# A mixture-of-experts kernel: short last expert tiles in two column groups, and expert weights split in two tiles from six slots

## The diff under test

For each expert the routing now also works out full_end, the tile at which its full tiles end: one less than the expert's end where it has more than three tiles and its last holds at most 64 rows. Such a last tile runs half_step: gate and up alternate matmul by matmul with 64 columns of rows each, gate into partitions 0 to 63 of psG, up into partitions 64 to 127 of psU, behind the transposes of the previous tile's activations. VectorE reads the 64 rows from there. Three further weight slots are added (stage_more); chunks are loaded two experts ahead and cut three in each of an expert's first two tiles. The count of down products is shifted by one.

```diff
+        few = sb("few", [E, 2], F32)
...
+            pe.matmul(psE[0:1, HALF:HALF + E], ncol[:, 0:1], upto[:], start=True, stop=False)
+            pe.matmul(psE[0:1, HALF:HALF + E], few[:, 0:1], ident[0:E, 0:E], start=False, stop=True)
...
+            link(z, dve.scalar_tensor_tensor(out=few[:, 0:1], in0=ncol[:, 2:3], scalar=float(P), in1=ncol[:, 3:4],
+                                             op0=ALU.mult, op1=ALU.subtract))
+            link(z, dve.tensor_scalar(few[:, 0:1], few[:, 0:1], float(P // 2), -1.0, ALU.is_ge, ALU.mult))
+            link(z, dve.tensor_scalar(few[:, 1:2], ncol[:, 2:3], float(MIN_TILES), None, ALU.is_gt))
+            link(z, dve.tensor_tensor(few[:, 0:1], few[:, 0:1], few[:, 1:2], ALU.mult))
...
+            link(z, dve.tensor_copy(full_end[0:1, 0:E], psE[0:1, HALF:HALF + E]))
...
-    CUT = [[0, 1], [2, 3], [4, 5]]
-    LOAD = [[3, 4], [5, 6], [7, 8]]
-    assert NCHUNK == 6 and len(CUT) == MIN_TILES
+    CUT = [[0, 1, 2], [3, 4, 5]]
+    assert NCHUNK == 2 * RING and len(CUT) < MIN_TILES
...
+        stage_more = sb("stage_more", [P, NCHUNK - RING, CHUNK], F32)
...
+        def slot(c):
+            return stage[:, c, :] if c < RING else stage_more[:, c - RING, :]
+
+        def load_chunk(act, e, c):
+
+            w = w_dram[c // PER_W]
+            n = CHUNK // w.shape[3]
+            k0 = c % PER_W * n
+            done = s_stage[c] if c < RING else s_more[c - RING]
+            act.dma_start(slot(c).rearrange("p (k n) -> p k n", k=n),
+                          w[at(nc, e, E - 1), :, k0:k0 + n, :].rearrange("o p k n -> (o p) k n")).then_inc(done, 16)
+
+        def cut_hi(act, e, par, c):
+
+            if c < RING:
+                act.wait_ge(s_stage[c], 16 * e + 32)
+            else:
+                act.wait_ge(s_more[c - RING], 16 * e)
+            act.activation(W[:, par, HI, c * CHUNK:(c + 1) * CHUNK], slot(c), ACT.Copy, scale=S_W).then_inc(s_whi, 1)
+
+        def cut_lo(dve, e, par, c):
+
+            dve.wait_ge(s_whi, NCHUNK * e + c + 1)
+            dve.scalar_tensor_tensor(out=W[:, par, LO, c * CHUNK:(c + 1) * CHUNK], in0=slot(c), scalar=S_W,
...
-                act.wait_ge(s_Y, i + 1)
+                act.wait_ge(s_Y, i + 2)
                 act.activation(y[:], psY[:], ACT.Copy, scale=idxs[:, 2:3].bitcast(F32)).then_inc(s_y0, 1)
 
             act.sem_inc(s_y0, 1)
+            for c in range(RING, NCHUNK):
+                load_chunk(act, 1, c)
...
                 def loads():
-                    if j == MIN_TILES - 1:
-                        alone(act, s_y, t0 + 1, s_past)
-                        load_bias(act, e + 1, 1 - par)
-                    for c in LOAD[j]:
-                        def load(c=c):
-                            alone(act, s_wlo, NCHUNK * e + NCHUNK + c - RING + 1, s_past)
-                            load_chunk(act, e + 1, c)
-                        if c < NCHUNK or par == 1:
-                            load()
-                        else:
-                            guarded(act, later, load)
+                    for c in CUT[j]:
+                        alone(act, s_wlo, NCHUNK * e + NCHUNK + c + 1, s_past)
+                        load_chunk(act, e + 2, c)
+
+                def next_bias():
+                    alone(act, s_y, t0 + 1, s_past)
+                    load_bias(act, e + 1, 1 - par)
...
+                    guarded(act, more, lambda: cut_one(2))
                 guarded(act, prev_guard, lambda: weigh_y(i - 1))
                 if j is not None:
-                    guarded(act, more, loads)
+                    guarded(act, later, loads)
+                if j == len(CUT) - 1:
+                    guarded(act, more, next_bias)
...
+            def step(i, e, par, j, more, prev_guard, rows=P):
+
+                up_at = P - rows
                 if j == 0:
                     dve.wait_ge(s_bias, 48 * e + 48)
                 dve.wait_ge(s_G, i + 1)
-                dve.scalar_tensor_tensor(out=gt[:], in0=psG[:], scalar=1.0 / (S_ROWS * S_W), in1=bias[:, par, 0:I],
-                                         op0=ALU.mult, op1=ALU.add).then_inc(s_gread, 1)
+                dve.scalar_tensor_tensor(out=gt[0:rows, :], in0=psG[0:rows, :], scalar=1.0 / (S_ROWS * S_W),
+                                         in1=bias[0:rows, par, 0:I], op0=ALU.mult, op1=ALU.add).then_inc(s_gread, 1)
...
-                dve.scalar_tensor_tensor(out=up[:], in0=psU[:], scalar=1.0 / (S_ROWS * S_W), in1=bias[:, par, I:2 * I],
-                                         op0=ALU.mult, op1=ALU.add).then_inc(s_uread, 1)
+                dve.scalar_tensor_tensor(out=up[0:rows, :], in0=psU[up_at:up_at + rows, :], scalar=1.0 / (S_ROWS * S_W),
+                                         in1=bias[0:rows, par, I:2 * I], op0=ALU.mult, op1=ALU.add).then_inc(s_uread, 1)
...
+                    guarded(dve, more, lambda: cut_lo(dve, e + 1, 1 - par, CUT[j][2]))
                 guarded(dve, prev_guard, lambda: finish_y(i - 1, 1 - par if j == 0 else par))
...
+                    t0, tf, t1 = start_of(dve, e), full_end_of(dve, e), start_of(dve, e + 1)
+                    for j in range(len(CUT)):
                         step(t0 + j, e, par, j, pair < PAIRS - 1 if par else None, pair > 0 if par == 0 and j == 0 else None)
-                    with dve.If(t1 > t0 + MIN_TILES):
-                        with dve.Fori(t0 + MIN_TILES, t1) as i:
-                            step(i, e, par, None, None, None)
+                    with dve.Fori(t0 + len(CUT), tf) as i:
+                        step(i, e, par, None, None, None)
+                    with dve.If(t1 > tf):
+                        step(tf, e, par, None, None, None, rows=P // 2)
...
+            def half_step(i, par):
+
+                pe.wait_ge(s_xTev, i + 1)
+                pe.wait_ge(s_gread, i)
+                pe.wait_ge(s_uread, i)
+                transpose_act(i - 1)
+                rows = P // 2
+                for k in range(KH):
+                    for n, (a, c) in enumerate(PASSES):
+                        flags = dict(start=k == 0 and n == 0, stop=k == KH - 1 and n == 2)
+                        gate = pe.matmul(psG[0:rows, :], xT[:, k, 0:rows, a], weights(par, c, k * I, I), **flags)
+                        up_ = pe.matmul(psU[rows:P, :], xT[:, k, 0:rows, a], weights(par, c, KH * I + k * I, I), **flags)
+                gate.then_inc(s_G, 1)
+                up_.then_inc(s_U, 1)
+                pe.wait_ge(s_xg, 16 * i + 32)
+                transpose_rows()
+                down(i - 1, par)
+
+            pe.sem_inc(s_Y, 1)
             pe.wait_ge(s_xg, 16)
             transpose_rows()
             with pe.Fori(0, PAIRS) as pair:
                 for par in range(2):
                     e = pair * 2 + par
-                    t0, t1 = start_of(pe, e), start_of(pe, e + 1)
+                    t0, tf, t1 = start_of(pe, e), full_end_of(pe, e), start_of(pe, e + 1)
                     step(t0, e, par, True, pair > 0 if par == 0 else None)
-                    with pe.Fori(t0 + 1, t1) as i:
+                    with pe.Fori(t0 + 1, tf) as i:
                         step(i, e, par, False, None)
+                    with pe.If(t1 > tf):
+                        half_step(tf, par)
             tt = start_of(pe, E)
             transpose_act(tt - 1)
             down(tt - 1, 1)
```

More of the change, by code:

```diff
@@ L96, in xattn_moe_kernel @@
         tile_start = whole.enter_context(nc.sbuf_tensor("tile_start", [1, 64], I32))
+        full_end = whole.enter_context(nc.sbuf_tensor("full_end", [1, 64], I32))
         slot_row = whole.enter_context(nc.sbuf_tensor("slot_row", [1, MAXT], I32))
@@ L138, in attention_and_routing @@
     x_rows, acc_rows, xn_rows, slots = g["x_rows"], g["acc_rows"], g["xn_rows"], g["slots"]
-    ident, tile_start, slot_row = g["ident"], g["tile_start"], g["slot_row"]
+    ident, tile_start, slot_row, full_end = g["ident"], g["tile_start"], g["slot_row"], g["full_end"]
     ctx_in, acc, xn_tab = g["ctx_in"], g["acc"], g["xn_tab"]
@@ L939, in experts @@
     slots, xn_tab, acc = g["slots"], g["xn_tab"], g["acc"]
-    ident, tile_start, slot_row = g["ident"], g["tile_start"], g["slot_row"]
+    ident, tile_start, slot_row, full_end = g["ident"], g["tile_start"], g["slot_row"], g["full_end"]
     W, stage, s_whi, s_wlo = g["W"], g["stage"], g["s_whi"], g["s_wlo"]
-    load_chunk, cut_hi, cut_lo = g["load_chunk"], g["cut_hi"], g["cut_lo"]
+    s_stage, w_dram = g["s_stage"], g["w_dram"]
     PAIRS = E // 2
     PER_W = NCHUNK // 3
-    CUT = [[0, 1], [2, 3], [4, 5]]
-    LOAD = [[3, 4], [5, 6], [7, 8]]
-    assert NCHUNK == 6 and len(CUT) == MIN_TILES
+    CUT = [[0, 1, 2], [3, 4, 5]]
+    assert NCHUNK == 2 * RING and len(CUT) < MIN_TILES
     with ExitStack() as ctx:
@@ L983, in experts @@
         s_bias = sem("bias_in")
+        s_more = [sem(f"chunk_in{r}") for r in range(RING, NCHUNK)]
         s_idxs = sem("scatter_idx_in")
@@ L1006, in experts, with full_end_of @@
```

(37 more changed lines are left out.)

## What the kernel has to compute

```python
logits = x @ gate_w.T + gate_b                       # x: 4096 rows, 1024 wide; 32 experts
topk_logits, topk_idx = jax.lax.top_k(logits, 4)
topk_weight = jax.nn.softmax(topk_logits, axis=-1)
xt, group_sizes = ...                                # 16384 rows sorted by expert
gate = jax.lax.ragged_dot(xt, w_gate, group_sizes) + b_gate[gid]   # 1024 -> 512
up = jax.lax.ragged_dot(xt, w_up, group_sizes) + b_up[gid]         # 1024 -> 512
gate = jnp.minimum(gate, 7.0)
up = jnp.clip(up, -7.0, 7.0)
activated = (up + 1.0) * gate * jax.nn.sigmoid(1.702 * gate)
outs = jax.lax.ragged_dot(activated, w_down, group_sizes) + b_down[gid]   # 512 -> 1024
y = jnp.sum(outs * topk_weight, ...)                 # over the four experts of a row
```

## The kernel as it stood

| what | value |
|---|---|
| median of 3 runs | 3167.7 us (3167.55 to 3170.44) |
| profiled execution, its own time | 3168.07 us |
| its span in the profile | 3166.0 us |
| TensorE matmuls busy | 3023.1 us, 95% of the span |
| VectorE / ScalarE / GpSimd busy | 1710.9 / 1187.7 / 562.4 us |
| DMA | 501.36 MB, mean 158 GB/s |
| mean granted TensorE clock | 0.984 |

### One profiled run, no edit

How to read it: one execution, slowest core, us unless ns; L and a number is a source line. 1 busy time by engine, 2 the same in 40 slices (tenths; PEclk the granted TensorE clock), 3 DMA queues, 4 the chain that set the end, 5 groups by cost and what they waited for, 6 DMA issues and landing times.

```text
span 3166.0 us, 44613 instructions
## 1 busy us (share of the span) xinstructions
PE 3023.1 (95%) x14944; PEld 1547.1 (49%) x14945; DVE 1710.9 (54%) x2851; ACT 1187.7 (38%) x1235; POOL 562.4 (18%) x502
## 2 busy tenths in 40 slices
PE   6798988979999999999999999999999999999997
PEld 2354544544454454455445445445455544544543
DVE  3687878664454544555544545555454544554532
ACT  2342423223343434344443434444343433442422
POOL 1022323331111111111111111111111111111111
PEclk8899999989999999999999999999999999999999
DMA  6766656555554555656555656665556555565432
GB/s 191 176 176 184 176 145 182 159 167 161 158 153 113 163 151 154 196 159 179 171 141 153 195 146 190 183 186 152 155 161 191 153 155 157 153 180 132 116 64 60
DMA packets 343541, 501.36 MB, mean 158 GB/s; under 512 B 190881, under 2 KB 190881, under 8 KB 343234
## 3 DMA queue, kind: packets, MB, share of 16 engines
q10 hardware_dynamic: 94576, 225.46, 21.5%
q0 software_dynamic: 45856, 152.33, 21.3%
q1 hardware_dynamic: 203058, 122.94, 14.7%
HBM read 354.64 MB, written 112.46 MB: 148 GB/s over the span
## 4 chain that ended last, share of the span: by engine, by line
PE 75%; DMA 1%; issue 0%; ACT 0%; DVE 0%; SPq 0%; POOL 0%; ACTq 0%; POOLq 0%
PE psG L1226 23%; PE psU L1226 23%; PE psY L1248 23%; PE psX L1232 4%; PE psA L1239 2%; DMA acc<-y,idxs 0%; DMA idxs<-slots 0%; DMA stage<-in_L_ffn_w_gate 0%; ACT xT L1092 0%; DVE y L1171 0%; ACT y L1103 0%; POOL acc L1083 0%; SPq L1019 0%; ACTq L1016 0%; SPq L1020 0%
## 5 line engine op out<-in xcount | busy, mean ns | idle before, releaser
L1226 PE MATMUL psG<-W,xT 128*128 128x512 f16 x3456 | 770.8, 379 | 2.9 <-ACT xT L1092 2.8
L1248 PE MATMUL psY<-W,aT 128*128 128x512 f16 x3456 | 769.4, 379 | 1.5 <-ACT aT L1096 1.4
L1226 PE MATMUL psU<-W,xT 128*128 128x512 f16 x3456 | 769.4, 379 | 0.0
L1226 PEld LDWEIGHTS psG<-W,xT 128*128 128x128 f16 x3456 | 338.1, 98 | 412.3 <-issue 3.9
L1248 PEld LDWEIGHTS psY<-W,aT 128*128 128x128 f16 x3456 | 338.0, 98 | 377.3 <-ACT aT L1096 1.9
L1226 PEld LDWEIGHTS psU<-W,xT 128*128 128x128 f16 x3456 | 338.1, 98 | 375.7
L127 DVE SCALAR_TENSOR_TENSOR W<-stage,W 128x2048 f16<-128x2048 f32 x192 | 438.6, 2284 | 6.9 <-ACT W L122 6.7
L1171 DVE SCALAR_TENSOR_TENSOR y<-bias,idxs,y 128x1024 f32<-128x1024 f32 x143 | 183.7, 1285 | 462.3 <-ACT y L1103 462.3
L1059 POOL DMA_INDIRECT acc<-y,idxs x143 | 224.9, 1573 | 1006.4 <-DVE y L1171 966.9
L122 ACT ACTIVATE W<-stage 128x2048 f16<-128x2048 f32 x192 | 365.9, 1905 | 51.0 <-issue 38.2
L651 PE MATMUL psM<-W,XT 128*128 128x512 f16 x1392 | 355.9, 379 | 8.6 <-DVE xr L896 8.6
(11 more groups left out here) (140 smaller groups left out, 2180.8 us busy)
## 6 DMA issues: line engine op xcount, KB each, us to landing
stage<-in_L_ffn_w_down ACTq DMA_DIRECT2D x62, 1024.0 KB, 6.3
stage<-in_L_ffn_w_up ACTq DMA_DIRECT2D x61, 1024.0 KB, 7.4
stage<-in_L_ffn_w_gate ACTq DMA_DIRECT2D x60, 1024.0 KB, 9.5
stage<-in_x SPq DMA_DIRECT2D x32, 512.0 KB, 5.3
xr<-in_x SPq DMA_DIRECT2D x32, 512.0 KB, 4.6
acc<-xr SPq DMA_DIRECT2D x32, 512.0 KB, 3.9
xn_tab<-x2h SPq DMA_DIRECT2D x32, 512.0 KB, 3.0
bias<-in_L_ffn_b_down ACTq DMA_DIRECT2D x32, 512.0 KB, 7.1
```

The source lines that it names most:

```text
L1226: op = pe.matmul(ps[:], xT[:, k, :, a], weights(par, c, offset + k * I, I), start=k == 0 and n == 0, stop=k == KH - 1 and n == 2)
L1248: op = pe.matmul(psY[:, h * HALF:(h + 1) * HALF], aT[:, k, :, a], weights(par, c, 2 * KH * I + k * H + h * HALF, HALF), start=k == 0 and n ...
```

## Forecast, written ahead of the run

The prediction took TensorE's matmuls to bound the expert stage: 3168 us less 55 us from 15 half tiles plus 3 us for routing and first loads gave 3116 us, range 3092 to 3146.

## Timing with the edit

Change in run time: -1.7%.

| | before | after |
|---|---|---|
| median | 3168.56 us (4 runs, 3167.55 to 3170.44) | 3115.04 us (4 runs, 3113.77 to 3119.14) |
| span of the profiled execution | 3166.0 us | 3113.9 us |
| TensorE matmuls busy | 3023.1 us | 2948.7 us |
| granted clock | 0.984 | 0.984 |
| TensorE waits for the transposed activations (psY behind aT) | 1.4 us, 1 time | 23.5 us, 17 times |

The ratio is 0.9834, 95% interval 0.9822 to 0.9846: 1.7% faster, 53.5 us. The span fell by 52.1 us.

What follows compares the result with a forecast made beforehand.

Steps and rivals of the forecast that it cites:

- The main cause: Gate and up in a half tile: if the two column groups stream at once, one product is saved, 5.2 us.
- TensorE bounds the stage: Expert stage: TensorE's matmuls fill the tile loop back to back, one tile in 16.85 us; other engines wait for it.
- The number of half tiles: Experts' last tiles: 16 tiles' worth of padding in 32 last tiles, so an estimated 15 become half tiles.
- 1.5 us given back in each: Half tile's down product: waits about 1.5 us, as ScalarE evacuates the previous tile's transposed activations only behind this tile's sigmoid.
- 3.7 us saved per half tile: Each half tile: what is left of the saved product after the wait, 3.7 us x 15 = 55 us.
- 3 us for the extra routing and the first loads: Extra routing arithmetic and three more first weight loads: an estimated cost of 3 us.
- Three weight cuts in a tile fit into ScalarE's time: ScalarE in a tile: a third cut adds an estimated 1.9 us, where it sits idle 4.9 us ahead of a sigmoid.
- three weight loads bunched in a tile lengthen: Second limit, the row buffer's round: three weight loads bunched in one tile make it longer; no separate size given.
- the round of the row buffer: Index load, weighting, bias, scatter: about 16.2 us where it catches up; a half tile of 13 us makes it lag 3 us.
- only a little: Row buffer's lag: with a slack of some 8 us, only a little of it was expected to reach TensorE.
- the forecast's slack of some 8 us: Row buffer's round: some 8 us of slack to absorb its lag before TensorE has to wait.
- The other side: Half tiles: column groups do not overlap, 10.4 us of matmuls stay, 1.5 us wait added, 3194 us; chance of slower 0.17.

## Afterwards

### Why the prediction was right, and where it missed

The forecast was 3116 us (3092 to 3146); measured 3115.04 us, from 3168.56. The mechanism was right in its main steps; that the two numbers lie within 1 us owes something to errors that cancelled.

**The main cause.** In the last tile of an expert with at most 64 rows, gate and up run in two column groups at once. In 16 such tiles 24 pairs of matmuls take 5.31 us, where gate and up took 10.36 us one after the other (2 x 5.18). With both products in the same group, and VectorE reading the up product there, the kernel took 3195.1 us instead of 3115.0, 5.0 us more for each of the 16. The Trainium skill, TensorEngine Tiling (Array Packing), section Key Properties, states that different tiles can load weights and multiply in parallel, and its section Theoretical Speedup gives up to 2 for a small dimension of at most 64; the trace agrees with a factor of 10.48 / 5.31 = 1.97.

**TensorE bounds the stage.** Right: a full tile still takes 16.85 us, and the span fell by 52.1 us, where 16 half tiles saved 54 and the start cost 1.4.

**The number of half tiles, 15 estimated from padding of 16 tiles in 32 last tiles.** Nearly right: the profile counts 384 / 24 = 16.

**1.5 us given back in each, since ScalarE evacuates the previous tile's activations only behind this tile's sigmoid.** Right, and nearly in size: 1.36 us in the last half tile, 22 us in the 16. The gap between pairs and down product is the 2.37 us that the forecast read as 2.35, but the row transposes behind the pairs fill 1.02 us of it, not 0.87. With the evacuation put ahead of the sigmoid the waits of the half tiles were gone and the time fell to 3093.6 us. The section PSUM Bottleneck of the same page of the Trainium skill says that after a speedup of 4 the copy out of PSUM may become the bottleneck. Here, at a speedup of 1.97 of two products, TensorE waits for such a copy, but by its place in the queue and not by its length (0.58 us).

**3.7 us saved per half tile.** A little too much: 3.37 us (16.85 - 13.48). Of the 5.18 us of a product, 1.36 go to the wait and 0.46 to what the forecast left out: the pairs take 5.31 us, not 5.18, the row transposes behind them 1.02, not 0.87, and the down product behind the wait 5.36, not 5.18. 16 x 3.37 = 54 us stands for 15 x 3.7 = 55 us; two small errors cancelled.

**3 us for the extra routing and the first loads.** 1.4 us by the first down product, which started at 746.94 us instead of 745.53, but as the sum of two terms that the forecast had not split. The three weight loads that ScalarE issues ahead of its first evacuation stand in the chain and cost 3.2 us: with the half tiles and the new routing but without these loads the first down product started at 743.78 us. That is 1.7 us earlier than before, so the routing's arithmetic showed no cost; why the start came earlier is open.

**Three weight cuts in a tile fit into ScalarE's time.** Right: with the six slots and the split but full tiles only, the kernel took 3170.4 us against 3169.8, ratio 1.0 (0.999 to 1.0009).

**Step that failed: "three weight loads bunched in a tile lengthen" the round of the row buffer, of which "only a little" would reach TensorE.** The bunched loads are issued a tile before a half tile that is an expert's fourth, the scatter's median landing fell from 8.3 to 6.3 us, and no down product of the changed kernel waited for the row buffer. The shortest distance between two index loads was 14.8 us before and 13.9 us after, not the 16.2 that the forecast took for the round's own pace from one pair of rows. It was the old spread of loads over three tiles that hurt beside half tiles: with the half tiles alone, with three weight slots as before, loads were issued in the fourth tile, the scatter beside them took 9.5 to 10.2 us, six more down products waited, and the kernel took 3120.1 us (3118.6 us on one chip with the changed kernel's 3116.3). The lateness alone did not reach TensorE: ScalarE waited 6.5 to 7.6 us for the row buffer's index load behind nine half tiles, and TensorE waited only behind the six where ScalarE next had two table loads of 1.28 us. That fits the forecast's slack of some 8 us, for which it gave no working. The second part of the change is thus worth nothing alone and 2 to 5 us with the half tiles (5.6 to 6.8 us in the expert stage, less the 3.2 us at its start); the forecast gave it no gain. Slots and spread were not tried apart.

**The other side.** The forecast priced column groups that do not overlap at 3194 us; put in one group they gave 3195.1 us. Its mechanism was sized rightly; that the numbers agree within 1 us is partly luck, as it counted 15 tiles for 16 and a wait of 1.5 us that measured 1.15 us in the first half tile of that run.

### What to carry to other kernels

When two products share a stationary operand of at most 64 columns, try to alternate them in two column groups: here a pair cost 0.215 us, as much as one full matmul. Then follow each instruction that used to run in the shadow of the removed product: a copy that stood behind an unrelated wait in its queue took back 1.4 of 5.2 us here, and moving it one line up returned most of that. A change that looks idle by itself, such as when loads are issued, can pay only once the tile beside it is short, so time the parts alone and together.

### What the runs showed of the hardware

Entering and leaving the two-group mode cost little. In the chain of waits the first pair takes 0.33 us instead of 0.21, and the 24 pairs 5.31 us instead of 5.18. With the evacuation put ahead of the sigmoid, the row transposes right behind the pairs took 1.02 us in all 16 half tiles, where they take 0.87 elsewhere. The Trainium skill, TensorEngine Tiling (Array Packing), section Key Properties, says that a change of tiling mode drains TensorE. The trace agrees in so far as both changes cost some 0.1 us; that the drain is what they cost is not shown.

A weight load of 64 columns took 110 ns, not less than one of 128 columns (98 ns in the full tiles, 110 ns in the products ahead of the expert stage), and yet the loads for both groups stayed hidden behind the pairs. The groups in the changed kernel's profile (busy us, mean ns; idle before):

```profile
L1328 PE MATMUL psU<-W,xT 128*64 128x512 f16 x384 | 85.9, 380 | 0.0
L1327 PE MATMUL psG<-W,xT 128*64 128x512 f16 x384 | 85.9, 380 | 0.0
L1328 PEld LDWEIGHTS psU<-W,xT 128*64 128x64 f16 x384 | 41.1, 110 | 0.0
L1327 PEld LDWEIGHTS psG<-W,xT 128*64 128x64 f16 x384 | 41.1, 110 | 38.4 <-issue 2.7
```

A scatter with addition of 512 KB landed in 6.3 us in the median with the loads bunched in two tiles, and in 8.3 us with them spread over three. It did so both with half tiles and with full tiles only. Right behind freshly issued bias and weight loads it took 9.5 to 10.2 us. So its time went with the loads around it.

On ScalarE a load of a function table took 1.28 us. The expert stage has 32 of them in each kernel, two at the start of every second expert, one before a weight cut and one before the sigmoid. With the half tiles alone, TensorE waited once more behind the six half tiles that had both loads issued in them and these table loads behind them, and behind none that had only one of the two (three each).
